# A transformer block with landmark attention and eight experts: one DMA moved on SyncE, and the order of a few ScalarE and VectorE operations at the joints of its loop bodies

## The chip, the cores and the metric

The kernel runs on one core of a Trainium2 chip. The metric is the device time of one launch in microseconds (us). The kernel has no collective and shares nothing with another core. Engines are called PE (TensorE, matrix products), ACT (ScalarE), DVE (VectorE), POOL (GpSimd) and SP (SyncE, which here only issues DMAs).

## The reference, cut to what matters

```python
def reference(x, x_txt, ...):                     # x (64,3,224,224), x_txt (64,128)
    h = concat(class_token, patches @ W + b) * pos_embed        # 65 image tokens
    h = concat(h, take(txtW.T, x_txt) + txtb)                   # + 128 text tokens, 5 classes
    h = h + landmark_attention(layernorm(h))      # 8 heads of 16, 64 segments, best 4
    n = layernorm(h)
    probs = softmax(gate(n)); keep the best 2 of 8, renormalise
    for e in range(8):                            # every expert on every token
        a = softmax(q k / 4) v @ Wo + bo
        y = layernorm(n + a) * g1 + be1
        z = gelu(gelu(y @ W1 + bf1) @ W2 + bf2)
        out += gate[e] * (layernorm(y + z) * g2 + be2)
    return h + out
```

Landmark attention scores each token against the mean key of 64 segments, keeps the best four segments, and attends to their tokens alone.

## The kernel before

Text tokens of one class are equal, so each of the 64 samples is held as 70 distinct tokens (65 and 5 classes, with counts). Eight samples make a **unit** of 560 columns (two halves of 280); there are eight units. Each unit is worked in eight **bodies**, one for each expert. A body of expert e is a hand-written software pipeline. On each engine it holds: the attention of expert e (eight samples: `shifted_scores`, `weights`, `weigh_values`, `sums`), projections and score maxima of expert e+1 (`project_k`, `project_q`, `project_v`, `maxima`), the feed-forward part of expert e-1, the second norm of expert e-2, and, in 17 slots called `landmarks(c, e, t)`, a share of the landmark attention of the next unit. The landmark work of a pair of samples begins in the second half of bodies 1 to 4 (`before_pair`) and ends in the first half of bodies 2 to 5 (`after_pair`). Bodies 6 and 7 embed the patches of a later unit. In the last unit there is neither, so only expert work is left. The engines' instructions are listed in program order, each with its own semaphore waits. An engine that waits holds all that is behind it.

What the change touches:

- **The shift row.** Scores of attention are shifted by each token's maximum. PE finds raw maxima (`maxima`, L550; reduced on DVE at L1384), transposes them, and DVE writes them as `shift` (L1390), once for each half of the samples. SP writes it to DRAM (`shiftd`, L401), waits for that, and loads it as one row of `qs` (L403). `shifted_scores` (L572) of the next body waits for the row of its half. In SP's queue the first half's row stands behind the load of `effn` (L409, 514 KB, which first waits for `z3_ready`), which is behind the sums' trip through DRAM (L447 to L451). Behind the row stand the gate row `grow` (L420), the second half's row, and then `stack` of the next body: three stores of keys (L378 to L381), three of queries (L383 to L387), and the loads `ks` and `qs` (L389, L392) that `maxima` waits for.
- **The end of a body on ACT.** `denominators` turns the softmax sums, in `cx`, into reciprocals: Ln, then Exp. In bodies 1 to 4 slot 16 follows: `lm_exp` (Exp of the even sample's landmark scores, tile `probs`) and `lm_chosen_t` (the copy of the odd sample's transposed marks out of PSUM), for which PE's `lm_key_counts` (L692) waits in slot 0 of the next body.
- **The head of a body on ACT.** `weights` of sample 0 (tile `pt`), then `high_k` (tile `kh`), slot 0, `high_q` (tile `qh`), `weights` 1, slot 1 (`lm_pen`: tiles `pen` and `cnt`), `weights` 2.
- **The head of a body on DVE.** After `attended` (L1401) come slot 0 with `lm_denominators` (L1475, L1477, L1479), then `low_k` (L1366), `low_q` (L1371), `sums` 0 (L1396), slot 1, `residual1` (L1407) and `sums` 1. `project_out`, PE's product with `cx`, waits for `low_k` and for `attended`.
- **pB.** At the end of some bodies PE puts one more large product there (`large_b1`): in body 5 DVE takes it out as `hB` (L1607), in body 2 as `acc` (L1603), in body 6 as `qf` (`gate_key_ready`), in body 0 ACT takes it as `ktok` (tile `htok`). `project_k` of the next body, also into pB, comes after.

ACT operations all show line 1026, PE's large products L500.

Of the kernel before, what the change touches and what calls it, by code (L numbers as in the profile page):

```python
# [86 lines left out]
def build(nc, x_in, xt_in, xr_in, const_in, shared_in, tokw_in, eatt_in, effn_in, outw_in, hidw_in, hidb_in, out):  # L87
    with ExitStack() as ctx:
# [249 lines left out]
        def _(sp):  # L338
# [14 lines left out]
            def unit(c, bodies):  # L353
# [99 lines left out]
                for e in bodies:  # L453
# [14 lines left out]
                    if c.expert(e):  # L468
                        sort_sums(e)
                    if c.expert(e):  # L470
                        load_effn(e)
                    if c.expert(e + 1):
                        shift(e + 1, 0)
# [550 lines left out]
        def _(act):  # L1024
# [20 lines left out]
            def denominators(c, f):  # L1045
                act.wait_ge(s_den, c.by(128) + (f + 1) * 16)
                A(lden[:, :], lden[:, :], ACT.Ln).then_inc(logden_ready, 1)
                act.wait_ge(logden_ready, c.by(E) + f + 1)
                A(rdx[:, :], lden[:, :], ACT.Exp, scale=-1.0).then_inc(rdx_ready, 1)
# [54 lines left out]
            def landmarks(c, e, t):  # L1104
                lm = c.unit(1)
                a, p = after_pair(e), before_pair(e)
                if lm and a is not None:
                    if t == 1:
# [14 lines left out]
                if lm and p is not None:  # L1123
                    if t in (9, 10):
                        lm_keep_scores(c, 2 * p, t - 9)
                    elif t in (11, 12):
                        lm_keep_scores(c, 2 * p + 1, t - 11)
                    elif t == 13:
                        lm_chosen_t(c, 2 * p)
                    elif t == 14:  # L1130
                        lm_pen(c, 2 * p)
                    elif t == 16:
                        lm_exp(c, 2 * p)
                        lm_chosen_t(c, 2 * p + 1)
# [30 lines left out]
            def body(c, e):  # L1165
                att, nxt, ffn, norm2 = c.expert(e), c.expert(e + 1), c.expert(e - 1), c.expert(e - 2)
                if att:
                    if e == 0:
                        act.wait_ge(lncount_ready, c.u + 1)
                    weights(c, e, 0)  # L1170
                if nxt:
                    high_k(c, e + 1)
                landmarks(c, e, 0)
# [50 lines left out]
                if att:  # L1224
                    denominators(c, e)
                landmarks(c, e, 16)
# [86 lines left out]
        def _(dve):  # L1313
# [156 lines left out]
            def lm_denominators(c, b):  # L1470
# [4 lines left out]
                V.tensor_tensor(p, p, cnt16[0:RP, b % 2, :, :], ALU.mult).then_inc(weighted_ready, 1)  # L1475
                dve.wait_ge(weighted_ready, i + 1)
# [50 lines left out]
            def landmarks(c, e, t):  # L1527
                lm = c.unit(1)
                a, p = after_pair(e), before_pair(e)
                if lm and a is not None:  # L1530
                    if t == 0:
                        lm_denominators(c, 2 * a)
                    elif t == 2:
                        lm_scores_of_chosen(c, 2 * a + 1)
                    elif t == 4:
                        lm_denominators(c, 2 * a + 1)
# [12 lines left out]
                if lm and e == 0:  # L1549
                    if t == 0:  # L1550
# [87 lines left out]
            def body(c, e):  # L1638
                att, nxt, ffn, second = c.expert(e), c.expert(e + 1), c.expert(e - 1), c.expert(e - 2)
                landmarks(c, e, 0)  # L1640
                if nxt:
                    low_k(c, e + 1)
                if nxt:
                    low_q(c, e + 1)
                if att:
# [123 lines left out]
```

## Time and profile before

| what | value |
|---|---|
| median of 3 runs | 2582.75 us (2580.55 to 2586.26) |
| profiled execution | 2581.9 us, its span 2580.1 us |
| PE busy | 2247.4 us, 87% |
| DVE, ACT, POOL busy | 1523.5 us, 1447.6 us, 382.9 us |
| chain that ended last | PE 67%, ACT 12%, DVE 9%, issue 6%, DMA 5% |
| on that chain, `shiftd<-shift` | 2% |
| DMA, mean | 118 GB/s, SP's queue 41.5% of 16 engines |
| `shiftd<-shift` | 128 issues of 4.4 KB, 1.6 us to landing (median) |
| `effn<-effn_in` | 64 issues of 514 KB, 6.5 us to landing (median) |

A matrix product of 280 columns is pipelined, so a busy PE is not a PE at its peak. In the timelines a number in square brackets is the idle time of the engine before the instruction and what ended it. "x2" means that two instructions are drawn together. Two that follow each other overlap by some 0.1 us at their ends, so distances between starts are the better measure of what an operation costs a queue.

### The profile page before, as it was taken

Reading aid. Unit: us, or ns where it says so; the run is one execution under the profiler, and the core shown is the slowest. Engines: PE = TensorE matmul, PEld = TensorE weight load, DVE = VectorE, ACT = ScalarE, POOL = GpSimd, SP = SyncE. Lnnn points to the kernel's source line nnn. Section 1 sums busy time; section 2 is a strip of 40 time slices with the busy share of each in tenths; the row PEclk is TensorE's granted clock in tenths of the full one; section 3 lists DMA queues with packets and bytes.
Section 4 is the critical chain, followed back from the end, with each engine's and each line's share of the span. In section 5 each row is a group of like instructions: output and inputs, shape, how many; then the busy total and the mean of one; then the engine's idle time right before and its main releaser. Section 6 shows DMA issues by size and latency. Waiting matters only on the chain.

```text
span 2580.1 us, 62105 instructions
## 1 busy us (share of the span) xinstructions
PE 2247.4 (87%) x23744; PEld 1704.1 (66%) x23744; DVE 1523.5 (59%) x4075; ACT 1447.6 (56%) x2457; POOL 382.9 (15%) x332
## 2 busy tenths in 40 slices
PE   2757899999999899998999899998999999888886
PEld 2635666776667666766667666776667776666664
DVE  4244577556765577556765577556675567665552
ACT  0131477556765576546665566655675567656654
POOL 0020022011210122001210022101220112110101
PEclk9957899999999999999999999999999999999997
DMA  3302533445444543445345434444445334344541
GB/s 98 95 1 68 151 110 109 132 124 144 120 122 130 156 121 108 117 125 151 106 122 149 123 115 130 133 128 137 123 120 142 111 101 130 110 131 131 138 122 52
DMA packets 196065, 305.70 MB, mean 118 GB/s; under 512 B 19992, under 2 KB 139864, under 8 KB 195400
## 3 DMA queue, kind: packets, MB, share of 16 engines
q1 hardware_dynamic: 195768, 301.64, 41.5%
q8 instruction: 199, 3.26, 0.5%
q14 instruction: 98, 0.80, 0.1%
HBM read 202.78 MB, written 98.79 MB: 117 GB/s over the span
## 4 chain that ended last, share of the span: by engine, by line
PE 67%; ACT 12%; DVE 9%; issue 6%; DMA 5%; SPq 1%; DVEq 0%; POOL 0%; ACTq 0%; POOLq 0%
PE pB L631 9%; PE pA L500 8%; PE pA L627 8%; PE pB L500 8%; PE pS L550 7%; PE pL L647 6%; PE pC L585 4%; ACT pt L1026 4%; PE pS L572 4%; PE pL L673 3%; PE pA L505 3%; DMA shiftd<-shift 2%; ACT r L1026 2%; DVE mx L1384 1%; ACT lms L1026 1%
## 5 line engine op out<-in xcount | busy, mean ns | idle before, releaser
L1384 DVE TENSOR_REDUCE mx<-pS 70x4 f32<-70x280 f32 x1024 | 409.9, 440 | 166.6 <-PE pS L550 162.5
L1026 ACT ACTIVATE pt<-pS,lncount 70x560 f32<-70x560 f32 x512 | 368.8, 720 | 204.4 <-PE pS L572 199.5
L1026 ACT ACTIVATE g<-pA,bf1c 128x280 f32<-128x280 f32 x512 | 245.8, 493 | 416.2 <-PE pA L627 415.5
L631 PE MATMUL pB<-g,effn 128*128 128x280 f32 x1024 | 351.7, 435 | 5.0 <-ACT g L1026 3.0
L1396 DVE COPY cxd<-pC 128x140 f32<-128x140 f32 x512 | 153.9, 300 | 308.0 <-PE pC L585 305.1
L627 PE MATMUL pA<-y,effn 128*128 128x280 f32 x1024 | 319.7, 404 | 2.0 <-DVE y L1416 1.5
L550 PE MATMUL pS<-ks,qs 127*70 127x70 f16 x4096 | 255.5, 202 | 43.1 <-DVE mx L1384 30.7
L550 PEld LDWEIGHTS pS<-ks,qs 127*70 127x70 f16 x4096 | 211.2, 115 | 123.9 <-DVE mx L1384 54.0
L572 PE MATMUL pS<-qs,ks 128*70 128x140 f16 x2048 | 215.6, 227 | 62.5 <-ACT pt L1026 32.6
L572 PEld LDWEIGHTS pS<-qs,ks 128*70 128x70 f16 x2048 | 164.8, 113 | 145.0 <-issue 49.5
L585 PE MATMUL pC<-pt,vtok 128*32 128x70 f32 x8192 | 232.6, 231 | 1.0 <-ACT pt L1026 0.5
L1267 POOL TENSOR_TENSOR r<-r,grow 128x560 f32<-128x560 f32 x64 | 87.8, 1373 | 910.2 <-ACT r L1026 910.2
L627 PEld LDWEIGHTS pA<-y,effn 128*128 128x128 f32 x1024 | 191.2, 191 | 47.0 <-issue 2.9
L585 PEld LDWEIGHTS pC<-pt,vtok 128*32 128x32 f32 x8192 | 144.4, 110 | 70.6 <-issue 25.6
L647 PE MATMUL pL<-patches,tokw 112*128 112x256 f32 x672 | 189.9, 401 | 1.1 <-DVE hA L1435 0.7
L631 PEld LDWEIGHTS pB<-g,effn 128*128 128x128 f32 x1024 | 159.7, 191 | 18.5 <-issue 7.2
L647 PEld LDWEIGHTS pL<-patches,tokw 112*128 112x128 f32 x672 | 125.4, 197 | 27.3 <-issue 1.5
L1446 DVE MAX8 top<-lms 112x8 f32<-112x68 f32 x320 | 54.5, 220 | 127.9 <-ACT lms L1026 127.9
L1275 POOL TENSOR_TENSOR acc<-acc,c 128x560 f32<-128x560 f32 x64 | 94.1, 1471 | 190.7 <-DVE c L1429 136.3
L1262 POOL TENSOR_SCALAR chosen<-lms 112x320 bf16<-112x320 f32 x64 | 64.4, 1007 | 385.1 <-DVE lms L1455 290.4
L673 PE MATMUL pL<-klm,qxf 128*128 128x135 f32 x640 | 117.8, 318 | 0.0
L1249 POOL TENSOR_TENSOR probs<-probs,rden 112x355 f32<-112x355 f32 x64 | 50.0, 781 | 393.1 <-DVE rden L1479 393.1
(196 smaller groups left out, 3786.0 us busy)
## 6 DMA issues: line engine op xcount, KB each, us to landing
patches<-x_in SPq DMA_DIRECT2D x48, 784.0 KB, 6.9
sumsd<-cxd SPq DMA_DIRECT2D x64, 560.0 KB, 2.9
effn<-effn_in SPq DMA_DIRECT2D x64, 514.0 KB, 6.5
kd<-kh SPq DMA_DIRECT2D x192, 140.0 KB
qd<-qh SPq DMA_DIRECT2D x192, 140.0 KB
ks<-kd SPq DMA_DIRECT2D x64, 420.0 KB, 4.3
qs<-qd SPq DMA_DIRECT2D x128, 210.0 KB, 3.4
cx<-sumsd SPq DMA_DIRECT2D x64, 280.0 KB
```

The lines of the kernel that those rows point to most:

```text
L500: last = mm(psum[:, k, 0:HC], lhsT, halves(rhs)[:, k], start=start, stop=stop)
L550: last = mm(pS[0:NT, hf, i * NT:(i + 1) * NT], qs[0:SHIFT, e % 2, h, tokens(b)], ks[0:SHIFT, e % 2, h // 2, tokens(b)], start=True, stop=True)
L572: last = mm(o, ks[0:KS, e % 2, p, tokens(b)], qs[0:KS, e % 2, 2 * p:2 * p + 2, tokens(b)], start=True, stop=True)
L585: last = mm(pC[s:s + 32, at:at + NT], vtok[e % 2][:, b * H + h, :], w, start=True, stop=True, tile_position=(0, s))
L627: mm(pA[:, hf, 0:HC], ef(f, "w1", k * D, (k + 1) * D), halves(x1[:, :])[:, hf], start=True, stop=True).then_inc(hidden_done, 1)
L631: last = mm(pB[:, hf, 0:HC], ef(f, "w2", k * D, (k + 1) * D), halves(g[:, k, :])[:, hf], start=(k == 0), stop=(k == FCH - 1), skip_group_c ...
L647: done = mm(pL[:, 0:4 * NP], tokw[:, j, :], patches[:, part % 3, k % PJ, :], start=(j == 0), stop=(j == KJ - 1))
L673: last = mm(pL[:, at:at + NTP + SEGS], qxf[:, b % 2, j * RP:j * RP + 128], klm[:, b, :], start=True, stop=True)
L1026: return nc.scalar.activation(out_, in_, f, **kw)
L1275: nc.gpsimd.tensor_tensor(acc[:, :], acc[:, :], z3[:, :], ALU.add).then_inc(expert_added, 1)
L1384: V.tensor_reduce(mx[:, b // 4, 4 * hf:4 * hf + 4, b % 4], pS[0:NT, hf, 0:HC].rearrange("p (h t) -> p h t", h=4), AX, ALU.max)\
L1396: V.tensor_copy(cxd[:, :, tokens(b)], pC[:, 0:2 * NT].rearrange("p (s t) -> p s t", s=2)).then_inc(sums_ready, 1)
```

## The change

SP issues the first half's shift row before the load of `effn`. On ACT `denominators` is cut in two, with slot 16 between Ln and Exp, and `lm_exp` of the even sample moves from slot 16 to slot 0 of the next body. In bodies 2 to 5 of units that have landmark work (`keys_first`) `high_k` comes before `weights` 0. On DVE `lm_denominators` is cut in two: its first operation is `lm_weighted`. For the even sample it stands behind `low_k`, then `sums` 0, then the rest of the denominators, then `low_q`. For the odd sample the order is as it was. The one-hot in body 0 moves from slot 0 to slot 1. No operation is added or removed.

```diff
--- before.py
+++ after.py
@@ -467,10 +467,10 @@
                         store()
                     if c.expert(e):
                         sort_sums(e)
+                    if c.expert(e + 1):
+                        shift(e + 1, 0)
                     if c.expert(e):
                         load_effn(e)
-                    if c.expert(e + 1):
-                        shift(e + 1, 0)
                     if c.expert(e - 1):
                         load_gates(e)
                     if c.expert(e + 1):
@@ -1042,9 +1042,11 @@
                 A(pt[0:NT, b % 2, :].rearrange("p (k c) -> p k c", k=2), pS[0:NT, :, 0:HC], ACT.Exp, scale=SCALE, bias=lncount[:, 1, b:b + 1])\
                     .then_inc(weights_ready, 1)
 
-            def denominators(c, f):
+            def log_denominators(c, f):
                 act.wait_ge(s_den, c.by(128) + (f + 1) * 16)
                 A(lden[:, :], lden[:, :], ACT.Ln).then_inc(logden_ready, 1)
+
+            def denominators(c, f):
                 act.wait_ge(logden_ready, c.by(E) + f + 1)
                 A(rdx[:, :], lden[:, :], ACT.Exp, scale=-1.0).then_inc(rdx_ready, 1)
 
@@ -1105,7 +1107,9 @@
                 lm = c.unit(1)
                 a, p = after_pair(e), before_pair(e)
                 if lm and a is not None:
-                    if t == 1:
+                    if t == 0:
+                        lm_exp(c, 2 * a)
+                    elif t == 1:
                         lm_pen(c, 2 * a + 1)
                     elif t == 3:
                         lm_probs_main(c, 2 * a)
@@ -1130,7 +1134,6 @@
                     elif t == 14:
                         lm_pen(c, 2 * p)
                     elif t == 16:
-                        lm_exp(c, 2 * p)
                         lm_chosen_t(c, 2 * p + 1)
                 if lm and e == 0:
                     if t == 2:
@@ -1164,12 +1167,16 @@
 
             def body(c, e):
                 att, nxt, ffn, norm2 = c.expert(e), c.expert(e + 1), c.expert(e - 1), c.expert(e - 2)
+                keys_first = c.unit(1) and after_pair(e) is not None
                 if att:
                     if e == 0:
                         act.wait_ge(lncount_ready, c.u + 1)
-                    weights(c, e, 0)
+                    if not keys_first:
+                        weights(c, e, 0)
                 if nxt:
                     high_k(c, e + 1)
+                if keys_first and att:
+                    weights(c, e, 0)
                 landmarks(c, e, 0)
                 if nxt:
                     high_q(c, e + 1)
@@ -1222,8 +1229,10 @@
                     act.preload_act_table_set(LN_EXP)
                 landmarks(c, e, 15)
                 if att:
+                    log_denominators(c, e)
+                landmarks(c, e, 16)
+                if att:
                     denominators(c, e)
-                landmarks(c, e, 16)
                 if e == E - 1 and c.unit(1):
                     act.wait_ge(class_counts_ready, c.u + 2)
                     A(lncount[:, 1, :], lncount[:, 0, :], ACT.Ln).then_inc(lncount_ready, 1)
@@ -1467,12 +1476,16 @@
                 dve.wait_ge(neg_ready, i + 1)
                 V.tensor_tensor(p, p, bc(negmax[0:RP, b % 2, :, None], 2, NTP), ALU.add).then_inc(lm_scores_ready, 1)
 
-            def lm_denominators(c, b):
+            def lm_weighted(c, b):
                 i = c.by(UB) + UB + b
                 p = probs[0:RP, b % 2, :, :]
                 dve.wait_ge(exp_done, i + 1)
                 dve.wait_ge(cnt_ready, i + 1)
                 V.tensor_tensor(p, p, cnt16[0:RP, b % 2, :, :], ALU.mult).then_inc(weighted_ready, 1)
+
+            def lm_denominators(c, b):
+                i = c.by(UB) + UB + b
+                p = probs[0:RP, b % 2, :, :]
                 dve.wait_ge(weighted_ready, i + 1)
                 V.tensor_reduce(den[0:RP, b % 2, :], p, AX, ALU.add).then_inc(den_ready, 1)
                 dve.wait_ge(den_ready, i + 1)
@@ -1528,11 +1541,10 @@
                 lm = c.unit(1)
                 a, p = after_pair(e), before_pair(e)
                 if lm and a is not None:
-                    if t == 0:
-                        lm_denominators(c, 2 * a)
-                    elif t == 2:
+                    if t == 2:
                         lm_scores_of_chosen(c, 2 * a + 1)
                     elif t == 4:
+                        lm_weighted(c, 2 * a + 1)
                         lm_denominators(c, 2 * a + 1)
                 if lm and p is not None:
                     if t in (9, 10):
@@ -1547,7 +1559,7 @@
                     at_least(dve, shifted_done, c.by(64))
                     bar(c, 1, 0)
                 if lm and e == 0:
-                    if t == 0:
+                    if t == 1:
                         at_least(dve, class_counts_done, c.by(1) + 1)
                         cols = text_f[:, (c.u + 1) * UB:(c.u + 2) * UB] if c.static else text_f[:, bass.ds(c.u * UB + UB, UB)]
                         V.tensor_tensor(onehot[:, :, :], bc(cols[:, :, None], 2, NTP), bc(cc("tcol")[:, None, :], 1, UB),
@@ -1640,9 +1652,15 @@
                 landmarks(c, e, 0)
                 if nxt:
                     low_k(c, e + 1)
+                pair = after_pair(e) if c.unit(1) else None
+                if pair is not None:
+                    lm_weighted(c, 2 * pair)
+                    if att:
+                        sums(c, e, 0)
+                    lm_denominators(c, 2 * pair)
                 if nxt:
                     low_q(c, e + 1)
-                if att:
+                if att and pair is None:
                     sums(c, e, 0)
                 landmarks(c, e, 1)
                 if ffn:
```

## Rows read from the trace of the kernel before

**Rows 1.** What TensorE waited for, whole span: us in total, times, longest.
```profile
PE pL L692 <- ACT chosen_t L1026: 28.1, 29, 1.7
PE pS L572 <- DMA qs<-shiftd: 23.9, 17, 2.9
```

**Rows 2.** The same view for the last unit, 2293 to 2512 us.
```profile
PE pS L572 <- DMA qs<-shiftd: 15.2, 8, 2.9
...
PE pS L550 <- DMA qs<-qd: 2.4, 2, 1.4
```

**Rows 3.** The same view for 450 to 2260 us.
```profile
PE pS L572 <- DMA qs<-shiftd: 6.8, 7, 1.9
```

**Rows 4.** SyncE's timeline, body 5 of unit 3: start, us, instruction.
```profile
1341.91 0.46 SPq L409 DMA_DIRECT2D effn<-effn_in  x1
1345.56 0.34 SPq L401 DMA_DIRECT2D shiftd<-shift  x1
...
1349.76 0.64 SPq L403 DMA_DIRECT2D qs<-shiftd  x1
...
1354.30 0.65 SPq L403 DMA_DIRECT2D qs<-shiftd  x1
```

**Rows 5.** Timelines, DVE and PE, after body 5 of units 3 and 4.
```profile
1350.87 0.78 DVE L1607 SCALAR_TENSOR_TENSOR hB<-pB,shared,hA 128x560 f32<-128x560 f32 x1
...
1351.95 0.40 PE L572 MATMUL pS<-qs,ks 128*70 128x140 f16 x4 [1.34 <-DMA qs<-shiftd]
1352.19 1.16 PE L500 MATMUL pB<-xr,eatt 128*128 128x280 f32 x4
...
1644.98 0.78 DVE L1607 SCALAR_TENSOR_TENSOR hB<-pB,shared,hA 128x560 f32<-128x560 f32 x1
...
1645.91 1.18 PE L500 MATMUL pB<-xr,eatt 128*128 128x280 f32 x4 [0.62 <-DVE hB L1607]
```

**Rows 6.** Timelines of the last unit: ACT, SyncE, PE.
```profile
2293.08 0.34 SPq L401 DMA_DIRECT2D shiftd<-shift  x1
...
2478.03 1.37 ACT L1026 ACTIVATE cx<-cx 128x560 f32<-128x560 f32 x2
...
2481.73 0.73 ACT L1026 ACTIVATE kh<-pB,eatt 128x560 f16<-128x560 f32 x1 [0.32 <-PE pB L500]
...
2483.32 0.59 SPq L378 DMA_DIRECT2D kd<-kh  x1
...
2495.11 0.46 PE L550 MATMUL pS<-ks,qs 127*70 127x70 f16 x8
...
2503.26 0.33 SPq L401 DMA_DIRECT2D shiftd<-shift  x1
```

**Rows 7.** DMA issues by line, 1308 to 1318 us, then 1341 to 1352 us.
```profile
effn<-effn_in SPq DMA_DIRECT2D x1, 514.0 KB, 4.5
...
effn<-effn_in SPq DMA_DIRECT2D x1, 514.0 KB, 7.1
```

**Rows 8.** Timelines of ACT, PE and DVE, head of body 4, unit 3.
```profile
1284.63 1.37 ACT L1026 ACTIVATE cx<-cx 128x560 f32<-128x560 f32 x2
...
1286.96 0.34 PE L692 MATMUL pL<-count_t,chosen_t 64*128 64x71 bf16 x5 [0.88 <-ACT chosen_t L1026]
...
1288.48 0.73 ACT L1026 ACTIVATE qh<-pA,eatt 128x560 f16<-128x560 f32 x1 [0.34 <-PE pA L500]
...
1290.61 0.72 ACT L1026 ACTIVATE pt<-pS,lncount 70x560 f32<-70x560 f32 x1
...
1291.08 0.29 DVE L1396 COPY cxd<-pC 128x140 f32<-128x140 f32 x1
...
1291.74 0.45 PE L585 MATMUL pC<-pt,vtok 128*32 128x70 f32 x16
```

**Rows 9.** Timelines of ACT and DVE, head of body 3, unit 3.
```profile
1252.97 0.73 ACT L1026 ACTIVATE qh<-pA,eatt 128x560 f16<-128x560 f32 x1 [0.60 <-PE pA L500]
...
1254.75 0.80 DVE L1407 SCALAR_TENSOR_TENSOR y<-pB,cbo,xr 128x560 f32<-128x560 f32 x1
```

## The prediction

> **What bounds the kernel now.** I read the page's chain first, whose shares stand in the table above: TensorE (PE) carries two thirds of it, ScalarE (ACT), VectorE (DVE) and DMA little. So only idle time of PE, or ACT and DVE work that PE waits for, can be won. Then the waits of PE. Two of them are what the edits touch: PE waits for the shift row (23.9 us in 17 places) and, for the chosen marks' copy, 28.1 us in 29 places [rows 1]. By stretch, eight row waits with 15.2 us stand in the last unit, where no landmark work fills the bodies [rows 2]; seven with 6.8 us stand at the end of body 5 of units 0 to 6 [rows 3]; two more (1.8 us) stand elsewhere. None stands after another body. SyncE's own timeline shows why the row is late, and timelines of three body heads show what is late next. One span is 2580.1 us; the profiled execution took 2581.9 us, 0.85 below the median of the runs, 2582.75.
>
> **Edit 1, the row ahead of `effn`.** In body 5 SyncE issues the 514 KB load at 1341.91, the shift is ready and its 4.4 KB write is issued at 1345.56, and the second hop (L403) can only be issued at 1349.76: 4.2 us, where the other row of a quiet queue takes some 1.4 (the median over all 128 is 1.6, the page's sixth part) [rows 4]. Moved ahead, the first hop costs that 1.4, so the row arrives 2.8 us earlier. In the body shown PE waited 1.34 us for it, so all the wait goes. The gain is not 1.34, though. Right behind stands `project_k` into pB, and pB is released by DVE's `hB` (L1607): that operation starts at 1350.87, and where the row was no obstacle the product followed 0.93 us after `hB` started (the 0.62 us wait at 1645.91 is that case: `hB` at 1644.98) [rows 5]. So the product can start at 1351.80 and not earlier, against 1352.19: gain 0.39. The same reading of the seven ends of body 5 gives 0, 0, 1.0, 0.4, 0, 0.1 and 0.1: 1.6 us of the 6.8. The place at 286 us (1.4 us wait) is held at 0.5 by ACT's copy of `ktok` out of pB, and the one in body 6 of unit 6 is held at 0 by `gate_key`. Together 2 us.
>
> In the last unit no such copy stands behind (but for one body, `acc`). There ACT comes next: it turns the denominators (two operations on `cx`, pitch 1.27 us for both), then the first weights, then the high keys 0.61 after. In the body at 2478.03 the keys could start at 2478.03+1.27+0.61 = 2479.91, against 2481.73: gain 1.8 [rows 6]. The eight places give 1.4, 0.8, 0.9, 0, 2.7, 1.0, 1.8, 1.5, together 10 us of the 15.2.
>
> What the edit delays: `effn` goes out after the row, about 1347.7 instead of 1341.9. It lands in 4.5 us with little beside it and in 7.1 with the 560 KB of sums just ahead [rows 7] and is first used some 20 us later, in the next body's first norm; cost nothing. The gate row (280 KB) is used later still. The second row is the real question, as it now follows both loads: it is ready 5.4 us after the first in the last unit and 6.3 in landmark bodies, and `effn` goes out 2.2 after the first. By the two landings above the loads are through 6.7 (2.2+4.5) to 9.3 us (2.2+7.1, for 280 KB behind `effn` are less than the 560 that stood ahead of it) after the first shift; with an empty queue the second row would land at 6.8 (5.4+1.4) or 7.7. I take 7.1 and 7.7, near the lower end, since the sums are through by then: hardly a delay. Before, without landmark work, the second row stood behind the first and the gate row (in body 5 it had landed at 1354.30, 8.8 after the first shift) [rows 4]; so the keys' stores (L378), queued behind it, come earlier, by 1.2 to 2 us, and the loads that `maxima` waits for move with the body. From L378 to the first `maxima` there are 11.8 us (2483.32 to 2495.11) [rows 6], almost all of it transfers; the 2.4 us already waited there [rows 2] may fall by 0.7 or return elsewhere. I count 0.
>
> Of the Trainium skill, page "DMA: Bandwidth & Descriptors", section "Queues, rings and completion order", one rule speaks against the edit: each DMA engine takes the descriptors of a ring in ring order, so what is put behind a large load waits for it. The 4.2 us above agree; and by that rule alone the second row inherits the wait that the first one loses. That is the first rival below, priced from rows.
>
> **Edit 2, marks' copy between Ln and Exp; keys before weights.** Head of body 4: Ln and Exp start at 1284.63 (1.27 together), then the landmark Exp (0.39), then the marks' copy; PE waits 0.88 for it [rows 8]. The copy now starts after Ln, at 1285.27, so PE's wait goes. But this head is an ACT queue: the same operations must be done before `weights` 2 at 1290.61, and what the new order saves is ACT's own idle time there, 0.34 before `qh` and a little before those weights: 0.4 us. DVE checks this: its denominator operations leave the gap before `low_k` and go behind it, Exp of the denominators comes 0.45 later and 0.44 of idle time goes, so the first residual stays where it was and the second sums too, at 1291.08+0.29 = 1291.37; PE's L585, at 1291.74, can then start at about 1291.40 [rows 8]. Gain 0.34. So for the heads of bodies 2, 4 and 5, in the seven units with attention: 21 x 0.35 = 7.4 us, not 21 x 0.88.
>
> The head of body 3 is another case. There `project_k` is held by `acc`, ACT already idles 0.33 before the keys and 0.60 before `qh` [rows 9], and the marks' copy is on time. The weights and the landmark Exp, formerly done in that idle time, now stand between keys and `qh` (0.61+0.39 against 0.60 of idle time left: `qh` 0.3 late), and DVE does its 1.3 us of denominators after `low_k` instead of before it: the residual, at 1254.75 [rows 9], comes about 0.8 later and PE's third product of weights 0.4 to 0.5. Loss 0.45 x 7 = 3.2 us. Net of all heads: -4.2 us. Unit -1 has four heads without attention, where the copy waited 1.0 for the Exp, but DVE's next step is held by its own queue: -0.3. The one-hot's move in body 0 (0.75 us of DVE) goes from one idle gap to another: nothing; uncovered it would be 8 x 0.75 = +6.
>
> **Sum.** -10 (last unit) -2 (other rows) -4.2 (heads) -0.3 = -16.5, of which I keep 16 since the second row's 0.3 lies in every body of the last unit: 2581.9 - 16 = 2565.9 for the profiled execution, 2567 against the median.
>
> **Rivals.**
> (a) The second row inherits the wait (the skill's rule at full price). With both loads through 9.3 us after the first shift, L378 comes at 10.0; first `maxima` to first shift takes 8.1 (2495.11 to 2503.26), L378 to `maxima` 11.8: 29.9 us a body, where the last unit now takes 30.0, seven bodies from 2293.08 to 2503.26 [rows 6]. The 10 us vanish: 2577. For it: the 7.1 us landing [rows 7]. Against: the sums stood ahead of `effn` then. 15%.
> (b) The heads give nothing or lose a little, because DVE's late denominators cost 0.3 to 0.4 in every head: net 0 to +3 instead of -4: 2571 to 2574. 15%.
> (c) Every wait removed is won: 21 x 0.9 for the copy, 23.9 for the rows: about -40, 2543. Against: `hB`, ACT's queue and 1291.37 above. 6%.
> (d) Slower: in all 28 heads the residual comes 0.8 late, as I expect for body 3 only, since DVE stands waiting for the Exp behind the weights with `low_q` queued behind it. 28 x 0.8 = 22 against 12 won from rows and nothing from heads: +10, 2593. It decides from 0.43 us a head on, and is measurable from 0.6. Against: in bodies 2, 4 and 5 DVE has 0.26+0.18 of idle time to give back. 7%.
> (e) Nothing to measure: the second row lands late in landmark bodies too and takes 0.6 us (of the 1.6 that 9.3 would make of 7.7) to `maxima` in 21 of them: -16+13, 2580. For it: the keys' stores go out right behind it there. Against: those bodies have landmark work ahead of `maxima`. 7%.
> The forecast: 50%.
>
> **Numbers.** About 0.2% (5 us) is what a measurement of this kernel can tell from no change. Forecast, (b), (c) and nearly all of (a) are faster: 0.80. Same, from (e), part of (a) and (b): 0.13. Slower: 0.07. The range: the low end takes the forecast with heads at 0.6 and the last unit at its full 17.6, 2556; the high end takes in (a), (b) and (e): 2580.
>
> **What would show it.** After: L401 to L403 of the first row 1.4 us everywhere; PE's wait for `qs<-shiftd` near 0; ahead of `project_k` at the end of body 5 a wait for `hB` instead; the last unit 10 us shorter, its first weights right behind ACT's second `cx`; L692's wait gone in bodies 2, 4, 5, body 3's head 0.4 longer; second row L401 to L403 below 2.2. Wrong if the second row takes over 3 us, if PE waits for `qs<-qd` in most bodies of the last unit, or if the residual is 0.4 or more later in bodies 2, 4, 5.

## The result: faster by 1.1%, more than forecast

The changed kernel takes 2553.44 us (median of 4 runs, 2551.91 to 2555.57), the kernel before, beside it, 2581.65 (4 runs). The ratio is 0.9893, 95% interval 0.987 to 0.9916. The forecast was 2567 in a range of 2556 to 2580: the direction is right, the size is not, and the time lies 2.6 us below the range. The profiled execution took 2553.15 us, 28.75 less than the one of before on which the sum was made.

The page of the changed kernel: busy time by engine, the chain's shares, and the landing of `effn`.

```profile
span 2551.4 us, 62105 instructions
...
PE 2241.5 (88%) x23744; PEld 1696.7 (67%) x23744; DVE 1528.1 (60%) x4075; ACT 1438.7 (56%) x2457; POOL 378.0 (15%) x332
...
PE 66%; ACT 12%; DVE 11%; issue 7%; DMA 3%; SPq 1%; DVEq 0%; POOL 0%; ACTq 0%; POOLq 0%
...
effn<-effn_in SPq DMA_DIRECT2D x64, 514.0 KB, 3.6
```

What TensorE waited for over the whole span of the changed kernel: us in total, times, longest.

```profile
PE pS L550 <- DMA qs<-qd: 7.6, 4, 4.8
...
PE pB L500 <- DVE hB L1619: 6.6, 7, 0.9
...
PE pL L692 <- ACT chosen_t L1026: 5.8, 8, 0.7
...
PE pS L572 <- DMA qs<-shiftd: 2.8, 3, 1.4
```

Both waits that the edits touch have nearly gone: 23.9 us in 17 places became 2.8 in 3, and 28.1 in 29 became 5.8 in 8 [rows 1]. Together 43 us of waiting disappeared and 28 us of time. In the place of the row's wait at the ends of body 5 stands one for `hB`, seven times 0.94 us; `project_k` starts 0.92 us after `hB` in all seven, where the forecast had 0.93.

SyncE's timeline after body 5 of unit 3, changed kernel (start, us, instruction). It answers to [rows 4].

```profile
1327.21 0.62 SPq L451 DMA_DIRECT2D cxd<-sumsd  x1
1331.26 0.33 SPq L401 DMA_DIRECT2D shiftd<-shift  x1
1333.45 0.63 SPq L403 DMA_DIRECT2D qs<-shiftd  x1
1334.13 0.43 SPq L409 DMA_DIRECT2D effn<-effn_in  x1
1334.78 0.36 SPq L420 DMA_DIRECT2D grow<-gated  x1
1336.67 0.34 SPq L401 DMA_DIRECT2D shiftd<-shift  x1
1338.66 0.65 SPq L403 DMA_DIRECT2D qs<-shiftd  x1
```

The first row's first hop takes 2.2 us where it took 4.2, and the second row, behind both loads, takes 2.0 (L401 to L403). Over all bodies the median of either row is 1.37 us; the first row's was 2.09 before. The first row is over 2 us in 12 bodies of 64, where the forecast had 1.4 everywhere. The second row is over 3 us in two (six before).

The head of body 4, unit 3, changed kernel: timelines of ACT, DVE and PE. It answers to [rows 8].

```profile
1272.44 0.66 ACT L1026 ACTIVATE cx<-cx 128x560 f32<-128x560 f32 x1
1272.73 0.34 PE L692 MATMUL pL<-count_t,chosen_t 64*128 64x71 bf16 x5
1273.00 0.71 ACT L1026 ACTIVATE kh<-pB,eatt 128x560 f16<-128x560 f32 x1
...
1273.83 0.80 DVE L1375 SCALAR_TENSOR_TENSOR kh<-pB,eatt,kh 128x560 f16<-128x560 f32 x1
...
1275.12 1.21 PE L500 MATMUL pB<-cx,cwo 128*128 128x280 f32 x4
...
1276.62 0.72 ACT L1026 ACTIVATE pt<-pS,lncount 70x560 f32<-70x560 f32 x1
1276.83 0.79 DVE L1416 SCALAR_TENSOR_TENSOR y<-pB,cbo,xr 128x560 f32<-128x560 f32 x1
1277.40 0.43 PE L572 MATMUL pS<-qs,ks 128*70 128x140 f16 x4 [0.43 <-ACT pt L1026]
1277.54 0.29 DVE L1405 COPY cxd<-pC 128x140 f32<-128x140 f32 x1
...
1277.97 0.45 PE L585 MATMUL pC<-pt,vtok 128*32 128x70 f32 x16
```

The second shift, with which the body before it ends, starts at 1272.27 here and at 1285.55 before. Counted from it, the third weights are at 4.35 us (5.06 before), the residual L1416 at 4.56 (4.81), the second sums at 5.27 (5.53) and the third L585 at 5.70 (6.19). So this head gave 0.49 us, not 0.34. In body 3 the same marks are residual 6.15 (5.41) and third L585 7.29 (6.80): +0.49 where +0.45 was forecast.

**A ruler finer than the clock on the wall.** Executions lie up to 12 us from their kernel's median (mostly within 9). The time from one second shift to the next is the length of a body. Compared unit by unit between two executions of one kernel, the median difference over units 0 to 6 is at most 0.02 us in bodies 1 to 6, though a single body can be off by 1.7. So what an edit does to a landmark body is read from the median over units 0 to 6 of the difference in that length, and every kernel below is told by both. Against the repeated profile of the changed kernel (the repeat below), in us for each body:

| kernel | body 2 | body 3 | body 4 | body 5 | sum x 7 |
|---|---|---|---|---|---|
| before | +0.61 | -0.49 | +0.48 | +0.53 | +7.9 |
| before, repeated | +0.62 | -0.49 | +0.50 | +0.55 | +8.3 |
| row edit alone | +0.62 | -0.50 | +0.49 | +0.54 | +8.0 |
| heads' edits alone | -0.01 | 0.00 | -0.01 | -0.02 | -0.3 |
| changed, first profile | 0.00 | 0.00 | 0.00 | 0.00 | 0.0 |
| old order in body 3 | -0.01 | -0.49 | -0.01 | -0.02 | -3.7 |
| weights first again | +0.31 | -0.28 | +0.22 | +0.37 | +4.3 |
| marks' copy behind | +0.21 | -0.01 | +0.20 | +0.19 | +4.1 |
| sums ahead of residual | -0.01 | -0.05 | -0.05 | -0.16 | -1.9 |
| body 3 old, sums ahead | 0.00 | -0.45 | -0.06 | -0.17 | -4.8 |
| and centred copy earlier | +0.04 | -0.49 | -0.22 | -0.22 | -6.2 |
| second row ahead too | 0.00 | 0.00 | +0.69 | +0.41 | +7.7 |

### The profile page after: what moved, and what is told of

Same layout as the page of the kernel before. It is cut to its first block, busy times and chain, and to the rows that moved or that the text cites. A ratio compares the mean times of both kernels' runs of the same rounds, so it can differ in the third digit from the quotient of the medians.

```text
span 2551.4 us, 62105 instructions
## 1 busy us (share of the span) xinstructions
PE 2241.5 (88%) x23744; PEld 1696.7 (67%) x23744; DVE 1528.1 (60%) x4075; ACT 1438.7 (56%) x2457; POOL 378.0 (15%) x332
## 4 chain that ended last, share of the span: by engine, by line
PE 66%; ACT 12%; DVE 11%; issue 7%; DMA 3%; SPq 1%; DVEq 0%; POOL 0%; ACTq 0%; POOLq 0%
PE pB L631 10%; PE pA L627 8%; PE pA L500 7%; PE pB L500 7%; PE pS L550 7%; PE pL L647 6%; PE pC L585 4%; ACT pt L1026 3%; PE pA L505 3%; PE pS L572 3%; PE pL L673 3%; ACT r L1026 2%; DVE mx L1393 1%; ACT lms L1026 1%; DVE lms L1464 1%
## 5 line engine op out<-in xcount | busy, mean ns | idle before, releaser
L585 PE MATMUL pC<-pt,vtok 128*32 128x70 f32 x8192 | 232.2, 231 | 4.1 <-DVE cxd L1405 0.9
L585 PEld LDWEIGHTS pC<-pt,vtok 128*32 128x32 f32 x8192 | 144.7, 109 | 74.3 <-issue 31.2
L1284 POOL TENSOR_TENSOR acc<-acc,c 128x560 f32<-128x560 f32 x64 | 88.1, 1377 | 191.5 <-DVE c L1438 137.1
```

The lines of the kernel that those rows point to most:

```text
L585: last = mm(pC[s:s + 32, at:at + NT], vtok[e % 2][:, b * H + h, :], w, start=True, stop=True, tile_position=(0, s))
L1284: nc.gpsimd.tensor_tensor(acc[:, :], acc[:, :], z3[:, :], ALU.add).then_inc(expert_added, 1)
```

## The experiments

### The two halves, and both kernels again

The row edit alone: the kernel before with `shift(e + 1, 0)` ahead of `load_effn(e)` on SyncE and nothing else.

> The kernel before with the first half's shift row ahead of effn, and nothing else. My working for this part: 10 us in the last unit, 2 elsewhere, so about -12 (ratio 0.9955). The changed kernel took 28 us off in all, and its profile shows 13 places fewer or shorter in which TensorE's granted clock was at its lower level (94.7 against 81.2 us lost in 2 us windows). If those come with the row's waits (theory: PE idle waiting for the row is what the clock falls after), this kernel shows the changed kernel's few dips and takes -18 to -20 (0.993). If the dips are chance from one execution to the next, their number here has nothing to do with the row, and the time is -12 give or take 4.

Measured: 2566.97 us (12 runs) beside 2578.84 for before (17 runs); ratio 0.9961, 0.9944 to 0.9978. That is -12 us by the medians, as forecast, with all heads as before (table); from the second shift ahead of the last unit to the end this profile is 9.9 and 10.2 us shorter than the two of before, where 10 were forecast. Between 320 and 2490 us it holds six short stretches of low granted clock against nine and seven before, and the -18 to -20 us of the other theory did not come.

The heads' edits alone: the changed kernel with SyncE's old order.

> The changed kernel with effn ahead of the row again: only the edits of ScalarE and VectorE. Measured from the joints of the two traces they are worth -8.0 us in 28 heads (bodies 2, 4, 5 by 0.63, 0.49, 0.52, body 3 losing 0.49) and -1.9 in unit -1: -10 (0.996). The reading on record had -4.5 (0.998). Rival: with the row late again, the heads' gain in body 5 is eaten by the row's wait after it, so that the heads give under 7.

Measured: 2565.65 us (6 runs); ratio 0.9951, 0.9931 to 0.997: -13 us by the medians, three times the net 4.5 of the prediction's heads and unit -1. The bodies' lengths give 8 us of it.

> The changed kernel unaltered. Time 0.989 of before again. If the low-clock stretches of TensorE are chance, their places and number between 320 and 2480 us differ from the five of the first profile (552, 1126, 1712, 2298, 2484 us); if they belong to the program they come at the same bodies.

Measured: 2555.0 us (5 runs); ratio 0.9901, 0.988 to 0.9922, -24 us. The halves add up (12 + 13). By the bodies' lengths the heads' share is 7.9 and 8.3 us, against the two profiles of before. The stretches of low clock have moved: of the first profile's five places (553, 1126, 1714, 2297 and 2485 us) two come again, at 1715 and 2299 us, and four are new.

> The kernel before unaltered, for a second profile. If low-clock stretches are chance, the nine of the first profile between 320 and 2480 us (512, 1052, 1100, 1138, 1152, 1724, 2032, 2274, 2422 us) fall elsewhere and may be 4 to 9; if they follow PE's long waits for the row, those at 1052 and 2422 us are there again, and their number stays near nine.

Measured: 2574.76 us in one profiled execution, against 2581.9 in the profile on which the prediction's sum was made. That first execution lay 3 us above the median of the 17 runs, 2578.84, and 7 above this one. Between the spans of the two repeats lie 18.2 us, where the first pair has 28.7; what makes the difference is told below, term by term. It has seven stretches of low clock instead of nine, and none at 1052 or 2422 us.

### Body 3 with its old order

```diff
-                    if t == 0:
+                    if t == 0 and e != 3:
                         lm_exp(c, 2 * a)
...
                     elif t == 16:
+                        if e == 2:
+                            lm_exp(c, 2 * p)
                         lm_chosen_t(c, 2 * p + 1)
...
-                keys_first = c.unit(1) and after_pair(e) is not None
+                keys_first = c.unit(1) and after_pair(e) is not None and e != 3
...
-                pair = after_pair(e) if c.unit(1) else None
+                pair = after_pair(e) if c.unit(1) and e != 3 else None
```

> The changed kernel, with the old order kept in body 3 alone (the landmark exponential between the denominators' exponential and the marks' copy, the first weights ahead of the high keys, the landmark denominators ahead of the low keys). Theory: the new order costs body 3 +0.49 us in each of 7 units (third L585 from 6.80 to 7.29 us behind the second shift), by +0.74 us on VectorE up to the residual; the old one gives 3.4 us back: 0.9987 of the changed kernel, about 2551.5 us beside its 2555, about -27 us against before. Rival: body 3 was longer for the stretches of low granted clock that fell into it, not for its order: 2555 us, -24.

Measured: 2556.77 us (6 runs, 2551.89 to 2566.83), ratio 0.9917, 0.9898 to 0.9936. Body 3 is 0.49 us shorter in each of the seven units and no other body has changed: the theory's 3.4 us are there, and they can't be seen in a median that is no surer than 5 us. This run's profile holds eight short stretches of low granted clock, against six in the repeat of the changed kernel.

### Which half of the heads' edits carries the gain

The first weights ahead of the high keys again; all else as changed.

```diff
-                keys_first = c.unit(1) and after_pair(e) is not None
+                keys_first = False
```

> The changed kernel, with the first weights ahead of the high keys again in all landmark bodies; all else as changed. Theory (VectorE's chain sets the third L585: low keys, landmark product, first sums, landmark sum, low queries, residual, second sums stand without an idle gap from 1.56 to 5.56 us behind the second shift): low keys start some 1.15 us later, of which 0.9 to 1.15 reach the second sums, so 28 heads lose about 0.7 to 0.9 us each: +20 to +25 us over the changed kernel, 2575 to 2580 us, that is as before's heads or worse. Rival (ScalarE's chain sets it, whose work is the same in either order): no change, 2555 us.

Measured: 2555.55 us (5 runs), ratio 0.9912, 0.9899 to 0.9925. By the time alone the rival would have it. The bodies say otherwise: +0.31, -0.28, +0.22, +0.37 us. My +0.7 to +0.9 was wrong in one reading: ScalarE starts such operations 0.6 us apart, so the keys come 0.61 us later, not 1.15, and VectorE had spent 0.2 of that waiting for the landmark Exp anyway; another 0.1 goes in the gap before the first sums, and no row says why. The mechanism is right, as the head of body 4 shows (this kernel, same timelines; second shift at 1273.26):

```profile
1275.42 0.80 DVE L1375 SCALAR_TENSOR_TENSOR kh<-pB,eatt,kh 128x560 f16<-128x560 f32 x1 [0.57 <-ACT kh L1026]
...
1276.28 1.21 PE L500 MATMUL pB<-cx,cwo 128*128 128x280 f32 x4 [0.46 <-DVE kh L1375]
...
1278.14 0.79 DVE L1416 SCALAR_TENSOR_TENSOR y<-pB,cbo,xr 128x560 f32<-128x560 f32 x1
...
1278.85 0.29 DVE L1405 COPY cxd<-pC 128x140 f32<-128x140 f32 x1
...
1279.29 0.45 PE L585 MATMUL pC<-pt,vtok 128*32 128x70 f32 x16 [0.30 <-DVE cxd L1405]
```

The residual is 0.32 us later than in the changed kernel, the second sums 0.32, and the third L585 0.33, and it now shows a wait for those sums. VectorE's chain sets it.

The marks' copy behind the denominators' Exp again, high keys still first.

```diff
                 if att:
                     log_denominators(c, e)
-                landmarks(c, e, 16)
                 if att:
                     denominators(c, e)
+                landmarks(c, e, 16)
```

> The changed kernel, with the marks' copy behind the denominators' second operation again in all bodies; high keys stay ahead of the first weights. Theory: the copy ends 0.66 + 0.14 us later (the second exponential now follows the logarithm at once, with its gap of 0.14 us), L692 goes from 0.46 to about 1.2 us behind the second shift, the query projection with it, and the high queries from 2.34 to about 2.7; on VectorE the low queries stand at 3.87 and take up 0.3 of it, so that a head loses 0.1 to 0.4 us: +3 to +11 us over the changed kernel, 2558 to 2566. Rival: the high keys ahead of the weights carried all of the heads' gain: no change, 2555 us.

Measured: 2560.0 us (6 runs), ratio 0.9924, 0.991 to 0.9937. Bodies: +0.21, -0.01, +0.20, +0.19, inside the forecast 0.1 to 0.4 but for body 3, whose copy was in time before. So the copy's place is worth 4.1 us over the kernel. Weights first, above, costs 6.3 us in bodies 2, 4 and 5 and gives 2.0 back in body 3. In bodies 2, 4 and 5 the two amount to 1.5 of the 1.6 us by which the three differ between before and changed.

### VectorE's order in the head

The second sums ahead of the residual in landmark bodies.

```diff
+                early = c.unit(1) and after_pair(e) is not None
+                if att and early:
+                    sums(c, e, 1)
                 if ffn:
                     residual1(c, e - 1)
-                if att:
+                if att and not early:
                     sums(c, e, 1)
```

> The changed kernel, with the second sums ahead of the residual on VectorE in landmark bodies. The products for them (second L585) end at 4.69 us behind the second shift, VectorE is free of the low queries at 4.56, and the residual holds the sums until 5.27. Theory (VectorE's order sets the third L585): the sums start at 4.75, the third L585 comes from 5.70 to about 5.47, where the third weights' exponential sets it; -0.23 us in 21 heads and up to -0.5 in the 7 of body 3: -5 to -8 us, 2547 to 2550. Rival: the residual, now 0.4 us later, delays the square and the norm's chain behind it (L500 on the squares at 7.52 us) by as much: no change or +5 us.

Measured: 2555.06 us (6 runs), ratio 0.9908, 0.9891 to 0.9924; bodies -0.01, -0.05, -0.05, -0.16, 1.9 us in all. The step that was forecast happened, and was taken back (this kernel, body 4, unit 3, timelines of PE, ACT and DVE; second shift at 1272.01):

```profile
1276.77 0.30 DVE L1405 COPY cxd<-pC 128x140 f32<-128x140 f32 x1
...
1277.50 0.45 PE L585 MATMUL pC<-pt,vtok 128*32 128x70 f32 x16
...
1279.89 0.53 DVE L1477 TENSOR_TENSOR probs<-probs,negmax 112x355 f32<-112x355 f32 x1
...
1280.34 0.73 DVE L1434 COPY c<-pA 128x560 f32<-128x560 f32 x1
1280.46 0.51 ACT L1026 ACTIVATE probs<-probs 112x355 f32<-112x355 f32 x1 [0.27 <-DVE probs L1477]
```

The sums stand at 4.76 us instead of 5.27 and the third L585 at 5.49 instead of 5.70 (-0.21, forecast -0.23), and PE keeps those 0.22 us until 8.3 us. But VectorE has the same operations to do and no gap, so its subtraction is where it was, at 7.88, and the landmark Exp on ScalarE now waits 0.27 us for it. 0.05 is left. ScalarE's next weights stand behind that Exp and start only 0.06 us earlier than in the changed kernel. The first theory falls as a price, and the rival's mechanism (a later residual delays the norm) isn't what took it back.

The next kernels combine this with the old order in body 3, and then also take the centred copy from behind the subtraction:

```diff
                 V.tensor_reduce(negmax[0:RP, b % 2, :], p, AX, ALU.max, negate=True).then_inc(neg_ready, 1)
+                if between is not None:
+                    between()
                 dve.wait_ge(neg_ready, i + 1)
...
                         lm_probs_main(c, 2 * a)
-                        lm_exp(c, 2 * a + 1)
                     elif t == 4:
+                        lm_exp(c, 2 * a + 1)
                         lm_probs_rest(c, 2 * a)
...
-                        lm_scores_of_chosen(c, 2 * a + 1)
+                        lm_scores_of_chosen(c, 2 * a + 1, (lambda: keep_centred2(c, e - 2)) if c.expert(e - 2) else None)
...
-                if second:
+                if second and not early:
                     keep_centred2(c, e - 2)
```

> The changed kernel, with the old order in body 3 and the second sums ahead of the residual in all landmark bodies. If the gains of the two runs before add up body by body: body 3 -0.5 us and what the sums give there beside it (up to -0.5), bodies 4 and 5 -0.05 and -0.16, in 7 units: -5 to -8 us on the changed kernel, 2547 to 2550. Rival: what the sums' order gives is taken back later in the body, as in body 4, so that only body 3's 3.4 us stay: 2551.5.

Measured: 2550.0 us (6 runs, 2547.0 to 2552.72), ratio 0.9889, 0.9871 to 0.9907. By the bodies 4.8 us less than the changed kernel, just short of the 5 to 8: the sums gave body 3 nothing.

> As the run beside it, and in landmark bodies the copy of the second norm's centred values (L1434) stands between the negated maximum (L1475) and the subtraction (L1477) of the odd sample's landmark scores on VectorE, with that sample's exponential on ScalarE behind the next weights. Theory (VectorE, without a gap from 1.56 to 9.1 us behind the second shift, also takes back what the sums gave: the centred copy ends at 9.06, and L500 on the other product in pA starts at 9.21): the copy ends 0.5 us earlier, L500 then follows the probabilities' transpose, and 0.1 to 0.2 us come back in each of 28 heads: -3 to -5 us on the run beside it. Rival: TensorE has no gap left to close there: no change within 1 us by the bodies' lengths, or the later exponential makes its product wait and costs up to +5.

Measured: 2550.97 us (6 runs), ratio 0.9892, 0.9875 to 0.9909. By the bodies 1.4 us less than the kernel beside it (body 4 -0.16, the others within 0.05), not the 3 to 5 of the theory. In body 4 the centred copy starts 0.54 us earlier but its L500 only 0.10, because the transpose L709 ahead of it hasn't moved. What body 4 gained shows on ScalarE: this edit also puts the odd sample's landmark Exp behind the next weights, which start 8.71 us after the second shift where they started at 8.86, and 0.15 is nearly the body's 0.16. That fits the wait of 0.27 us above as what had taken the sums' gain back; no run moves the Exp alone. Both stand ahead of the kernel before by more than their intervals; against the changed kernel their 4 to 5 us are no more than the medians can tell, and the bodies' lengths are what speaks for them.

### The second row ahead of the load as well

The 514 KB of `effn` now stand behind the gate row and the second shift row.

```diff
-                    if c.expert(e):
-                        load_effn(e)
                     if c.expert(e - 1):
                         load_gates(e)
                     if c.expert(e + 1):
                         shift(e + 1, 1)
+                    if c.expert(e):
+                        load_effn(e)
```

> The changed kernel, with the loads of the network's weights and of the gates' row moved behind the second shift as well on SyncE's queue (the gates' row ahead of it, the weights behind). Theory of the prediction's rival that the second row inherits the wait: the waits of L572 on the second row, 2.8 us in 3 rows of the changed kernel, go too: -1 to -3 us. My theory: they are chance on a queue that is empty by then, and what they give lies within +-1 us by the bodies' lengths; if the weights come too late, the network's first activation (which waits for them) shows it as an idle time of its own, up to +10 us.

Measured: 2577.05 us (12 runs), ratio 0.9989, 0.9972 to 1.0006. Neither theory had this: +22 us, nearly all of what the change had given. What TensorE waited for in this kernel:

```profile
PE pS L550 <- DMA qs<-qd: 27.5, 23, 4.7
...
PE pB L500 <- DVE hB L1619: 6.6, 7, 0.9
```

One wait for a shift row is left (0.9 us), and the wait for the stacked queries has gone from 7.6 us in 4 places (10.8 in 7 in the repeat) to 27.5 in 23. Against the repeat's profile, 21 us shorter, bodies 4 and 5 give 8 us of the loss and the last unit 11. SyncE's timeline shows why (this kernel, end of body 4 of unit 3, then the changed kernel at the same place):

```profile
1318.06 0.65 SPq L403 DMA_DIRECT2D qs<-shiftd  x1
1318.77 0.42 SPq L409 DMA_DIRECT2D effn<-effn_in  x1
1319.29 0.61 SPq L378 DMA_DIRECT2D kd<-kh  x1
...
1325.60 0.34 SPq L389 DMA_DIRECT2D ks<-kd  x1
...
1328.56 0.82 SPq L392 DMA_DIRECT2D qs<-qd  x2
```

```profile
1310.15 0.59 SPq L378 DMA_DIRECT2D kd<-kh  x1
...
1314.89 0.34 SPq L389 DMA_DIRECT2D ks<-kd  x1
...
1317.82 0.32 SPq L392 DMA_DIRECT2D qs<-qd  x1
```

The 514 KB of `effn` are issued 0.5 us ahead of the keys' stores, so the chain of stores and loads that feeds the maxima starts behind them. From the keys' first store to their load pass 6.25 us here and 4.75 in the changed kernel (medians of 64). The idle time isn't in the network's first activation, where I had put it (the load is early enough for that), but two transfers on. The Trainium skill, page "DMA: Bandwidth & Descriptors", section "Queues, rings and completion order", says that on each DMA engine the descriptors of a ring are consumed in ring order. That what is put behind a large load waits for it follows from this, and the trace agrees, for the keys' stores here as for the row of before.

## Why the prediction was wrong

The sum's terms, with what two pairs of profiles show between the same marks: the first profiles of before and changed, and their repeats. (In the repeats' heads three bodies are 0.2 to 0.5 us longer than the others of their kind; by the medians the heads give 8.3.)

| term | forecast | first pair | the repeats |
|---|---|---|---|
| last unit and tail | -10 | -8.7 | -9.8 |
| other rows (body 6) | -1.5 | -3.2, of it 1.6 the clock | -1.0 |
| heads, units 0 to 6 | -4.2 | -7.8 | -7.3 |
| unit -1 and start | -0.3 | -1.9 | -1.5 |
| bodies 0, 1, 7 | -0.5 (the row at 286 us) | -7.1 | +1.4 |
| sum | -16.5 | -28.7 | -18.2 |

**The rows were right.** The last unit's places gave 0.61, 0.89, 0.95, 0, 2.6, 0.98, 1.83 and 2.5 us against 1.4, 0.8, 0.9, 0, 2.7, 1.0, 1.8 and 1.5; 10.4 together, against which one stretch of low clock in the first body took 1.6 in the first pair (the 0.61 is without it). The first is short and the last, which is the kernel's tail, long. Place by place this holds for the execution that was read and not for the kernel: between the repeats the same places give 0.4, 1.8, 0, 0, 1.8, 0.6, 1.1 and 4.0, and only the total is alike. At the ends of body 5 the cap by `hB` is confirmed by the product's start 0.92 us after it and by gains of 0, 0, 1.0, 0.4, 0, 0.1 and 0.1, as forecast (the 1.0 is without a stretch of low clock, the 1.6 of the table). The row alone gave 12 of the 12 forecast. Rival (a) falls for this change, the second row having a median of 1.37 us; its rule came true one step further on, with the load moved behind the second row too. One of the prediction's readings was wrong: 1354.30 is where the second row's second hop was issued, not where it had landed; no term rests on it.

**The step that failed is the price of bodies 2, 4 and 5.** The prediction put it as "the first residual stays where it was and the second sums too", hence 0.34 us a head, 7.4 in 21. The heads measured 0.62, 0.48 and 0.53: 11.4 us, and body 3 lost 3.4 (forecast 3.2), so the heads' term was 8.0 and not 4.2. I had added up the idle gaps that the timeline prints (0.44 us) against a later `attended`. Worked through for body 4, three terms were wrong. `attended` came 0.38 us later, not 0.45. The third L585 starts 0.14 us after the second sums end, not 0.03, so that with the sums where they stood the gain would have been 0.23. And the gap ahead of the residual, 0.2 us and not printed with a releaser, was left out: before, the residual stood at 4.81 us, behind sums at 4.40 that take 0.22 of VectorE's time, because it waited for L500 into pB (3.56 + 1.21 = 4.77), and that L500 waited for the low keys, which waited for the high keys behind the weights. With the keys first this L500 runs at 2.85 and the residual no longer waits for it. So the residual and the second sums came 0.25 us earlier, and PE's third L585, which had been behind ScalarE's weights, could take them: 0.71 us came free there (0.4 forecast), and 0.49 of it could be used until VectorE became the limit. The weights-first kernel tests this from the other side: 0.32 us more in the low keys' chain gives 0.33 at the L585. In bodies 2 and 5 the third L585 came 0.63 and 0.55 us earlier and the residual 0.25 and 0.31; why body 2 gains most isn't shown.

**Unit -1 was mis-sized too.** Its four heads have no attention; I held the copy's 1.0 us there to be covered by VectorE's queue. The first L692 (even sample), the second (odd sample) and `hB`, before and then changed:

```profile
126.81 0.48 PE L692 MATMUL pL<-count_t,chosen_t 64*128 64x71 bf16 x5 [0.72 <-ACT chosen_t L1026]
...
130.66 0.48 PE L692 MATMUL pL<-count_t,chosen_t 64*128 64x71 bf16 x5 [1.68 <-ACT chosen_t L1026]
...
216.20 0.80 DVE L1607 SCALAR_TENSOR_TENSOR hB<-pB,shared,hA 128x560 f32<-128x560 f32 x1 [6.62 <-PE pB L500]
```

```profile
125.99 0.48 PE L692 MATMUL pL<-count_t,chosen_t 64*128 64x71 bf16 x5 [0.72 <-ACT chosen_t L1026]
...
128.89 0.48 PE L692 MATMUL pL<-count_t,chosen_t 64*128 64x71 bf16 x5 [0.72 <-ACT chosen_t L1026]
...
212.89 0.80 DVE L1619 SCALAR_TENSOR_TENSOR hB<-pB,shared,hA 128x560 f32<-128x560 f32 x1 [6.62 <-PE pB L500]
```

From the first L692 to `hB` 89.39 us became 86.90: 0.62 us for each of four heads, and the odd sample's wait went from 1.7 to 0.7 us in each. The kernel with the copy behind the denominators and the one with the weights first have 86.86 too (no denominators and no weights are in this unit). The one with the old order in body 3 has the landmark Exp ahead of the marks' copy again at one of the four heads, and nothing else that acts in this unit; its wait there is back, and it has 87.76:

```profile
157.17 0.48 PE L692 MATMUL pL<-count_t,chosen_t 64*128 64x71 bf16 x5 [1.69 <-ACT chosen_t L1026]
```

So what does it there is the marks' copy ahead of the landmark Exp. How much of the 2.5 us reaches the end isn't settled: up to the first body's second shift the two pairs differ by 1.9 and 1.5 us, and from `hB` to that shift two executions of the kernel before differ by 2.4.

**The base was one execution.** The sum was taken from 2581.9 us, where 17 runs of before have a median of 2578.84. Sixteen less would have been 2563, and the changed kernel's medians are 2553.4 and 2555.0; so the median's miss is 8 to 9 us: 3.8 from the heads, 1.2 to 1.6 from unit -1 and the start, and some 3 to 4 that the medians can't place. Between the first two profiles 7 us more are jumps of mostly 1.6 to 1.7 us, either way, in bodies 0, 1 and 7, where the forecast had 0.5; between the repeats they come to +1.4. They go with short stretches in which the granted clock is 0.5. Before, by stretch (its length, busy us of PE, PE's weight loads, DVE, ACT and POOL, then the clock, the DMA engines' busy share and GB/s):

```profile
1148.00:1150.00 2.00, 1.83 (x49) 1.29 (x46) 0.78 (x4) 1.76 (x3) 0.00 (x0) 1.00 0.54 148
1150.00:1152.00 2.00, 1.12 (x4) 0.88 (x5) 0.91 (x2) 0.82 (x2) 0.00 (x0) 0.88 0.02 6
1152.00:1154.00 2.00, 2.00 (x8) 1.28 (x6) 1.35 (x2) 0.00 (x0) 0.00 (x0) 0.50 0.00 0
1154.00:1156.00 2.00, 2.00 (x24) 1.33 (x23) 0.20 (x2) 0.61 (x1) 0.00 (x0) 0.77 0.00 0
```

TensorE was idle for 0.9 us between 1150 and 1152, and its clock then went from 2.4 to 1.2 GHz. Between 320 and 2490 us the first profile of before has nine such stretches, its repeat seven, the changed kernel five and six (one of the six twice as long). The kernels with the new heads have 4 to 8. Whether the shorter waits make them rarer or the small numbers are chance is open: the ranges overlap.

**The range's low end was mis-added.** Heads at 0.6 us (12.6, less body 3's 3.2), 17.6 in the last unit, 2 for the other rows and 0.3 for unit -1 make 29.3, and 2582.75 less 29.3 is 2553.4 us, not 2556. That this meets the measured 2553.44 is luck, since the last unit gave 10 and not 17.6.

Rivals (b) and (d) needed VectorE late in bodies 2, 4 and 5, and there the residual came 0.25 to 0.31 us earlier; (e) needed a second row that lands late in landmark bodies, and its median there is 1.4 to 1.7 us; (c) counted the waits, and 43 us of them gave 28.

## What to carry to other kernels

A wait that goes is worth what the next limit leaves of it, so read all of a head's engines with their starts relative to one mark, and look at gaps between start times and not only at those that the view prints: the 0.2 us that I left out decided which operation was late. Price an edit in a repeated body by that body's length over the repeats, which told 0.05 us here where medians of six runs couldn't tell 3.4 us; and take the total from the median of many runs, not from the one that was profiled. On a queue like SyncE's here a large load is best put where nothing that TensorE waits for follows at once: ahead of the first row it cost 12 us; behind both rows, just ahead of the keys' stores, it cost 22; between the rows it made neither of them late by its median.

## What the runs showed that I had not expected

Moving one 514 KB load two places further down SyncE's order cost almost as much as the whole change had given (2577.05 against 2555.0 us). ScalarE's operations of 0.71 us start 0.60 to 0.63 us apart when nothing holds them, so one more ahead of an operation delays it by 0.6 and not by its duration. And the lengths of most bodies, of 29 to 41 us, repeat to 0.02 us by their median while whole executions scatter by 9 us and more: the spread sits in few places, in stretches of half clock worth up to 1.7 us each, in the start and in the last unit's waits.
